# Two routed attention stages: ranks and projections moved behind the level steps

**Profiler page.** The page is one execution under the profiler, slowest core; times in us unless marked ns, Lnnn a source line. Parts: engine busy times, 40 slices in busy tenths (PEclk is TensorE's granted clock), DMA queues, the critical chain, the costliest instruction groups (busy, mean ns, idle before and its releaser), DMA issues.

```text
span 195.9 us, 3914 instructions; the slowest of 8 cores (192.9 to 195.9 us)
## 1 busy us (share of the span) xinstructions
PE 172.7 (88%) x1534; PEld 107.0 (55%) x1534; DVE 126.6 (65%) x459; ACT 72.8 (37%) x182; POOL 21.8 (11%) x60
## 2 busy tenths in 40 slices
PE   0899889998999888898988999899999988889983
PEld 0586627683746344375753555458474634436842
DVE  0457799458999999654447624014899999964241
ACT  2745410455635440025035434431563544000440
POOL 7040320000010100132010000000001010013030
PEclk9999999999999999999999999999999999995899
DMA  6994000000000000000000000000000000000000
GB/s 159 247 334 176 5 0 3 0 0 5 0 0 5 0 3 0 0 3 0 0 2 0 5 0 0 3 0 0 0 0 3 3 2 3 0 0 0 5 0 27
DMA packets 1427, 4.87 MB, mean 25 GB/s; under 512 B 128, under 2 KB 896, under 8 KB 1280
## 3 DMA queue, kind: packets, MB, share of 16 engines
q1 hardware_dynamic: 1264, 4.42, 7.6%
q10 hardware_dynamic: 144, 0.20, 0.4%
HBM read 4.49 MB, written 0.13 MB: 24 GB/s over the span
## 4 chain that ended last, share of the span: by engine, by line
DVE 44%; PE 41%; issue 6%; ACT 5%; DMA 2%; POOL 0%; SPq 0%; DVEq 0%; ACTq 0%
DVE r_part L1110 15%; PE bank L281 7%; DVE r_part L1105 6%; PE bank L1276 4%; PE bank L1293 4%; DVE g_mx L1063 4%; PE bank L1251 3%; PE bank L286 3%; DMA c_sb<-c_dram 2%; PE bank L296 2%; ACT h_p L1015 2%; PE bank L867 1%; PE bank L845 1%; DVE g_oT L1070 1%; DVE a_mx L1402 1%
## 5 line engine op out<-in xcount | busy, mean ns | idle before, releaser
L281 PE MATMUL bank<-c_sb 128*128 128x256 f32 x118 | 32.8, 409 | 5.2 <-DMA c_sb<-c_dram 4.8
L1110 DVE TENSOR_SCALAR_CACHE_REDUCE r_part<-r_down,r_level 2x256 f32<-2x256 f32 x72 | 33.6, 466 | 2.6 <-ACT r_down L944 0.2
L286 PE MATMUL bank<-identb 128*128 128x512 bf16 x86 | 27.5, 398 | 4.2 <-DVE r_part L1105 1.2
L281 PEld LDWEIGHTS bank<-c_sb 128*128 128x128 f32 x118 | 21.2, 200 | 9.5 <-DMA c_sb<-c_dram 4.8
L286 PEld LDWEIGHTS bank<-identb 128*128 128x128 bf16 x86 | 6.9, 99 | 17.9 <-DVE r_part L1110 5.0
L1402 DVE TENSOR_REDUCE a_mx<-bank 128x2 f32<-128x512 f32 x16 | 10.3, 685 | 7.7 <-PE bank L1251 7.7
L1346 ACT ACTIVATE wide<-bank 128x512 f32<-128x512 f32 x16 | 9.0, 597 | 12.8 <-PE bank L1280 12.8
L1105 DVE SCALAR_TENSOR_TENSOR r_part<-r_e,r_level,c_sb 2x256 f32<-2x256 f32 x22 | 10.4, 472 | 0.7
L1276 PE MATMUL bank<-l_a,a_km 64*128 64x256 f32 x64 | 9.6, 389 | 0.7 <-ACT a_mT L1340 0.7
L1251 PE MATMUL bank<-a_km,l_a 64*128 64x512 f32 x32 | 9.7, 630 | 0.5 <-DVE a_km L1398 0.5
L1034 POOL TENSOR_TENSOR g_mb<-g_mx,c_sb 128x8 bf16<-128x8 f32 x4 | 1.4, 360 | 73.2 <-DVE g_mx L1063 73.2
(11 more groups left out here) (276 smaller groups left out, 315.7 us busy)
## 6 DMA issues: line engine op xcount, KB each, us to landing
w_sb<-w_dram SPq DMA_DIRECT2D x1, 2244.5 KB, 15.1
c_sb<-c_dram SPq DMA_DIRECT2D x1, 917.0 KB, 7.6
w_sb<-w_dram SPq DMA_DIRECT2D x1, 385.0 KB, 15.6
w_sb<-w_dram SPq DMA_DIRECT2D x1, 384.5 KB, 9.1
w_sb<-w_dram ACTq DMA_DIRECT2D x1, 193.0 KB, 3.6
c_sb<-c_dram SPq DMA_DIRECT2D x1, 129.0 KB, 3.5
x<-x_dram SPq DMA_DIRECT2D x1, 128.0 KB, 3.8
out_dram<-x SPq DMA_DIRECT2D x1, 128.0 KB, 2.0
```

The source lines that it names most:

```text
L281: pe.matmul(to[:, 0:T], ident, c_sb[:, 0:T], start=True, stop=True)
L286: pe.matmul(to[:, :], identb[:], identb[:].unsqueeze(1).to_broadcast([P, 4, P]), start=True, stop=True)
L1110: ins = dve.tensor_scalar(r_part[:], r_down[:, lap - 1, :], level, 0.0, ALU.min, ALU.add, accum_out=new_level)
```

**Starting point.**

| | value |
|---|---|
| median of 3 runs | 197.52 us |
| span of the profiled execution, slowest core | 195.9 us |
| spans of the 8 cores | 192.9 to 195.9 us |
| granted TensorE clock, mean of a core | 0.980 to 0.998 |
| busy PE, DVE, ACT, POOL | 172.7, 126.6, 72.8, 21.8 us |
| first block of level steps ends, first routed stage | 62.77 us |
| VectorE then reduces a maximum | 62.91 to 63.85 us |
| VectorE takes the first block's level | 63.77 us |
| first and second routed stage, last level step ends | 79.72 us, 172.91 us |
| first routed stage, first write of its output | 96.82 us |
| share of the chain that ended last: DVE, PE | 44%, 41% |

**Task.**

```
s = x @ routing_token                      # one row of 256 for queries, one for keys
for _ in range(50):
    a = logk - logsumexp(s + bb)
    bb = -relu(s + a)
scores = exp(s + a + bb)
sel_scores, sel_idx = top_k(scores, num_tokens)     # 64 queries, 128 keys
...
xq, ctx = rms(x[sel_q], gamma), rms(x[sel_kv], gamma)
q, k, v = xq @ Wq.T, ctx @ Wk.T, (ctx @ Wv.T) * scores_kv
attn = softmax(q @ concat(null_k, k).T * SCALE)
o = attn @ concat(null_v, v)
out = o @ Wout.T                           # scattered back to the picked tokens
```

**Modification.**

- Ranks: with the scores copied, TensorE forms all 256x256 differences of scores (a two-row matmul against rows of ones), adds a tiny bf16 term that settles ties, and ScalarE takes the sign with its row sums. This is done in the first block of level steps, ahead of the third and fourth score groups of the local attention and of the transposed maxima, which wait for the signs.
- Masks in columns: the exponentials of the shifted scores, and of the scores shifted by the underflow bound, are laid in columns (4 small matmuls) during the second block. Behind the last level step a matmul spreads the level to all partitions, one comparison gives the clipped and underflowed tokens, small bf16 matmuls count them, and four small VectorE operations turn the counts and sign sums into ranks.
- All 256 tokens are projected to queries and keys during the second block, with weights multiplied by gamma once on GpSimd. Behind the ranks, one-hot matmuls pick columns of those projections.
- Values: keys' values are still projected from gathered tokens. The null value is subtracted from every value, and its product with the output weights (made once, during the second gated layer) is added in the output projection. The probabilities are normalised before they are transposed, and the output is formed already turned.
- The last block's logarithm, its two products before it, and the key tile are gone.

```diff
+        def heavy_bias_tensor(pe, made):
+
+            pe.wait_ge(route_loaded, 16)
+            for n in range(PAIRS):
+                at = W_AT["h_o"][0] + n * D
+                ins = pe.matmul(bank[1][0:1, 0:D], w("null_vT")[:, n:n + 1], w_sb[:, at:at + D], start=n == 0, stop=n == PAIRS - 1)
+            ins.then_inc(made["made_psum"], 1)
...
+            pe.wait_ge(*S("stacked", 1))
+            for r in range(ROUTES):
+                for h in range(HALVES):
+                    pe.matmul(bank[DIFF_AT[r]][:, h * T:(h + 1) * T], r_own[:, h * P:(h + 1) * P], r_other[:, r, :],
+                              start=True, stop=False, skip_group_check=True)
+                    ins = pe.matmul(bank[DIFF_AT[r]][:, h * T:(h + 1) * T], identb[:], before[:, h * T:(h + 1) * T],
+                                    start=False, stop=True, skip_group_check=True)
+                ins.then_inc(S["diff_psum"], 1)
 
             pe.wait_ge(*S("mx", 1))
             scores(2)
             pe.wait_ge(*S("mx", 2))
             scores(3)
+            pe.wait_ge(*S("signs", 4))
...
-            for n in range(12, 15):
-                beat(1, n)
+            pe.wait_ge(*S("under", 1))
+            for k, row in enumerate((r_z, r_under)):
+                for h in range(HALVES):
+                    at = (k * HALVES + h) * ROUTES
+                    ins = pe.matmul(bank[ECOLS_AT][:, at:at + ROUTES], row[:, h * P:(h + 1) * P], c("pick", ROUTES),
+                                    start=True, stop=True, skip_group_check=True)
+            ins.then_inc(S["ecols_psum"], 1)
+            pe.wait_ge(normed, 3)
+            for part in range(2):
+                for h in range(HALVES):
+                    pe.matmul(bank[ALL_AT[2 * part + h]][:, :], yT_now[:, h * P:(h + 1) * P],
+                              h_wqk[:, part * H * DH:(part + 1) * H * DH], start=True, stop=True).then_inc(S["all_psum"], 1)
+
             pe.wait_ge(*S("oT", 2))
+            pe.wait_ge(*S("ec", 1))
             project_out(0)
             project_out(1).then_inc(S["out_psum"], 1)
+            pe.wait_ge(*S("rec", 2))
+            for n, (first, of) in enumerate(((earlier, each), (each, each))):
+                to = HALVES * ROUTES + n * ROUTES
+                pe.matmul(bank[RANKS_AT][:, to:2 * HALVES * ROUTES], first, of[:, 0:(HALVES - n) * ROUTES],
+                          start=n == 0, stop=False, skip_group_check=True)
             for n in range(18, STEPS + 1):
                 beat(1, n)
 
-            pe.wait_ge(*S("two", BLOCKS))
+            pe.wait_ge(*S("all_sb", 1))
+            pe.matmul(bank[LEVEL_AT][:, 0:ROUTES], r_level[(STEPS + 1) % 2][:].to_broadcast([ROUTES, P]), c("pick", ROUTES),
+                      start=True, stop=True, skip_group_check=True).then_inc(S["lb"], 1)
             pulse(pe, bank[7], 1)
-            pe.wait_ge(*S("ln", BLOCKS))
+            pe.wait_ge(*S("above", 1))
+            for k, (within, whole) in enumerate(((earlier, (1, 0)), (later, (0, 1)))):
+                at = k * HALVES * ROUTES
+                pe.matmul(bank[RANKS_AT][:, at:at + HALVES * ROUTES], within, r_above[:, k, :, :], start=False, stop=False,
+                          skip_group_check=True)
+                to, of = whole
+                ins = pe.matmul(bank[RANKS_AT][:, at + to * ROUTES:at + (to + 1) * ROUTES], each, r_above[:, k, of, :],
+                                start=False, stop=True, skip_group_check=True)
+            ins.then_inc(S["ranks_psum"], 1)
             pulse(pe, bank[7], 2)
-            pe.wait_ge(*S("key", 1))
-            for h in range(HALVES):
-                ins = pe.matmul(bank[1][:, h * ROUTES:(h + 1) * ROUTES], r_key[:, h * P:(h + 1) * P], c("pick", ROUTES),
-                                start=True, stop=True, skip_group_check=True)
-            ins.then_inc(S["cols_psum"], 1)
-            for r in (1, 0):
-                pe.matmul(bank[ROWS_AT[r]][:, 0:T], c("spread", ROUTES)[:, r * P:(r + 1) * P], r_key[:],
-                          start=True, stop=True, skip_group_check=True).then_inc(S["rows"], 1)
-                pulse(pe, bank[5], 3 if r else 2)
-
-            def gather(at, n):
+
+            def gather(to, of, at, slots, width):
 
                 for h in range(HALVES):
-                    ins = pe.matmul(bank[HX_AT][:, at:at + n], y[:, h, :], h_hot[:, h, at:at + n],
-                                    start=h == 0, stop=h == HALVES - 1, skip_group_check=True)
-                ins.then_inc(S["hx_psum"], 1)
-
-            def selected_values(half):
-                at = W_AT["h_v"][0] + half * T
-                pe.matmul(bank[HV_AT[half]][:, 0:T], h_xT[:, 0:NKV], w_sb[:, at:at + T],
-                          start=True, stop=True, skip_group_check=True).then_inc(S["hv_psum"], 1)
-
-            pe.wait_ge(*S("hot", 1))
-            gather(0, NKV)
-            keep_warm(pe, bank[5], 1)
-            pe.wait_ge(*S("hx", 1))
-            for t in range(PAIRS):
-                at = W_AT["h_k"][0] + t * P
-                ins = pe.matmul(bank[HK_AT[t // 2]][:, t % 2 * NKV:(t % 2 + 1) * NKV], w_sb[:, at:at + P], h_xT[:, 0:NKV],
-                                start=True, stop=True, skip_group_check=True)
-                if t % 2:
-                    ins.then_inc(S["hk_psum"], 1)
-            pe.wait_ge(*S("hot", 2))
-            gather(NKV, NQ)
+                    pe.wait_ge(*S("hot", of + h + 1))
+                    for t in range(PAIRS):
+                        n = t * len(to) // PAIRS
+                        a = (t - n * PAIRS // len(to)) * width
+                        ins = pe.matmul(bank[to[n]][:, a:a + width], h_all[:, h, at + t * P:at + (t + 1) * P],
+                                        h_hot[:, h, slots:slots + width], start=h + a == 0, stop=h == HALVES - 1, skip_group_check=True)
+                return ins
+
+            pe.wait_ge(*S("all_sb", 4))
+            gather((HQ_AT,), 0, 0, NKV, NQ).then_inc(S["gathered"], 1)
+            gather(HK_AT, 2, H * DH, 0, NKV).then_inc(S["gathered"], 1)
+            pe.wait_ge(*S("out_sb", 1))
+            for h in range(HALVES):
+                ins = pe.matmul(bank[HX_AT][:, 0:NKV], y[:, h, :], h_hot[:, h, 0:NKV], start=h == 0, stop=h == HALVES - 1)
+            ins.then_inc(S["gathered"], 1)
             pe.wait_ge(*S("wv", 1))
-            pe.wait_ge(*S("cols", 1))
-            for h in range(HALVES):
-                ins = pe.matmul(bank[1][:, 8:9], h_hot[:, h, 0:NKV], h_wv[:, h:h + 1], start=h == 0, stop=h == HALVES - 1)
+            for h in range(HALVES):
+                ins = pe.matmul(bank[RANKS_AT][:, 16:17], h_hot[:, h, 0:NKV], h_wv[:, h:h + 1], start=h == 0, stop=h == HALVES - 1)
             ins.then_inc(S["w_psum"], 1)
...
-            for u in range(2):
-                pe.wait_ge(*S("hq", u + 1))
-                for j in range(2):
+            for j in range(2):
+                for u in range(2):
                     for cc in range(2):
                         rows = slice(j * DH, (j + 1) * DH)
                         ins = pe.matmul(bank[6 + j][cc * NQ:(cc + 1) * NQ, u * T:u * T + NKV + 1], h_q[rows, 2 * u + cc, :],
                                         h_k[rows, 2 * u + cc, :], start=True, stop=True, skip_group_check=True)
-                    if u:
-                        ins.then_inc(S["hs_psum"], 1)
-            keep_warm(pe, bank[2], 1)
-            selected_values(1)
+                ins.then_inc(S["hs_psum"], 1)
...
+            pe.matmul(bank[HV_AT][:, :], h_xT[:], w_sb[:, at:at + H * DH], start=True, stop=True).then_inc(S["hv_psum"], 1)
+            pe.wait_ge(*S("hp", 2))
+            pulse(pe, bank[HO_AT], 1)
             for j in range(2):
...
                 for u in range(2):
...
+                    pe.wait_ge(*S("hpn", 2 * j + u + 1))
+                    ins = pe.transpose(bank[PT_AT[j]][:, u * P:(u + 1) * P], h_pn[:, 2 * j + u, :], ident)
                 ins.then_inc(S["hpT_psum"], 1)
...
+            pulse(pe, bank[7], 1)
+            pe.wait_ge(*S("hv", 1))
             pe.wait_ge(*S("hpT", 2))
...
+            for j in range(2):
                 for cc in range(2):
...
+                    for t in range(2):
+                        head = 4 * t + 2 * cc + j
+                        ins = pe.matmul(bank[HO_AT][t * DH:(t + 1) * DH, (2 * j + cc) * NQ:(2 * j + cc + 1) * NQ],
+                                        h_v[:, head * DH:(head + 1) * DH], h_pT[:, 2 * j + t, cc * NQ:(cc + 1) * NQ],
+                                        start=True, stop=True, skip_group_check=True)
             ins.then_inc(S["ho_psum"], 1)
-            keep_warm(pe, bank[1], 2)
...
-                ins = pe.transpose(bank[2][:, j * P:(j + 1) * P], h_o[:, 2 * j:2 * j + 2, :].rearrange("p t d -> p (t d)"), ident)
...
-            keep_warm(pe, bank[1], 1)
+            keep_warm(pe, bank[7], 1)
             pe.wait_ge(*S("hoT", 1))
             for j in range(2):
                 for cc in range(2):
```

(139 more changed lines are left out.)

132 lines of the change are left out of this document (60 added, 72 removed), and 2 rows, old and new, of the table ROUTE_SEMS.

**Predicted.** Each routed stage was taken as bound by VectorE's dependent level steps, then a serial chain over all engines. Savings of 3.2 us less a 1.4 us stall give 1.8 us per stage, 3.6 in all: 193.8 us, range 190.8 to 196.8.

**After the run.** Slower: a run takes 2.4% more time than it did.

The changed kernel takes 202.74 us (median of 5 runs, 200.69 to 203.14) against 197.52 us (five runs of the kernel before, 197.19 to 197.82). The ratio to the kernel before is 1.0241, 95% interval 1.0214 to 1.0268. 193.8 us had been forecast.

What follows compares the result with a forecast made beforehand.

Steps and rivals of the forecast that it cites:

- The stall of VectorE at the end of the first block: First block of each routed stage: VectorE waits for the block's logarithm behind late local-attention exponentials, costing about 1.4 us per stage.
- The low clock: Second stage, last level step to score matmuls: 11.9 us instead of 9.0 at low granted clock, expected to stay in part.
- From the last level step to the scores: Each routed stage, last level step to score matmuls: 9.0 us becomes 7.0 us, saving 2.0 us per stage.
- The picking: Behind the ranks in each routed stage: sixteen picking matmuls at 0.29 us each, about 4.5 us.
- Behind the scores: After each stage's score matmuls: rescaling and later transposes go, normalising and a bias matmul come in, net gain 1.2 us.
- The all-token projections beside the second block: Second block of level steps in each routed stage: the projections of all tokens fit beside it.

**Why the prediction was wrong.**

The main cause of the 2.4%: the score differences and signs were put into the first block of level steps, ahead of work on which the block's end depends. Without them the kernel took 196.3 us instead of 202.74, ratio 0.9934 instead of 1.0241. What delays the block's end is their time on TensorE and the low clock behind it; the sign passes on ScalarE ended before TensorE was through with the score groups that follow (62.04 against 63.3 us).

- **The stall of VectorE at the end of the first block was mis-sized; this is the step that failed.** The prediction had 1.4 us per stage, from 2 us of TensorE work. It had the mechanism: late exponentials, a logarithm wanted at once, VectorE waiting. Measured from the first projection of the local attention to the level, it is 3.64 us on the slowest core (15.47 to 19.11 us), VectorE idle for 3.22 us of it. In the second stage it is 3.61 us (141.50 to 156.96 before, 145.57 to 164.64 after). Three parts by the runs: 0.94 us is there with full-row matmuls in the same place; 1.18 us more is the alternation of matmuls over 4 and over 128 rows, 3.36 us of work instead of 2.17; 1.52 us is the low clock right behind it (19.11 us on the slowest core, 17.59 us on the one core that kept its clock). The prediction priced four-row matmuls at the rate of full-row ones in an unbroken stream, and gave the clock no part here. With the four-row matmuls put together, and the 128-row ones behind them, 0.63 us of the 1.18 came back at full clock; then the signs on ScalarE held up the block.
- **The low clock.** The prediction took it as a part of the second stage that would stay there. On the slowest core it left that place: from the last level step to the score matmuls the second stage now takes 7.21 us (180.57 to 187.78), where it had taken 11.9. It appeared at the end of the differences, on seven of eight cores in each stage, on the slowest core right behind them at 61.2 us and again from 156 us on. (The profiles of the kernels with the bias moved, and with the values scaled later, both with the same alternation, have it on six and five cores in the first stage and on eight and five in the second.) With the 4-row and the 128-row matmuls grouped it was three of eight cores in the first stage and none in the second; with full-row operands in the differences none in either, and the kernel took 199.39 us. So the fall in this place goes with the few-row matmuls and their alternation, by one profiled execution of each kernel. A second kind of low stretch does not. In four of five executions of the changed kernel a core had a mean clock of about 0.963. No trace shows these executions, but that of the kernel with the bias matmuls moved has such a core (0.964), and on it a third stretch, at 0.50 from about 96 to 103 us. From the value products of the first routed stage to the next layer's transposes that core took 9.57 us, against 6.58 us on the slowest core of the profiled changed kernel. With full-row differences, and with grouped ones, some cores had 0.961 to 0.964 too, and no core of the kernels without differences did (0.979 at least). This speaks for the added TensorE work and not for the rows alone, but it is not shown; why it falls on which core stays open.
- **The bias matmuls were left out of the sum.** The change text has them in the second gated layer; they stand there in the chain with 0.97 us. With them moved behind that layer's last matmul the routed stage began 0.65 us earlier; the kernel took 201.33 us, ratio 1.0197, with an interval that overlaps that of the changed kernel.
- **From the last level step to the scores: right, a little high.** 2.0 us were forecast; at full clock the stretch fell from 8.98 to 7.22 us (85.43 to 92.65), 1.76 us. The picking took 3.81 us as one piece against 4.5 forecast, but the spreading of the level began only 0.68 us behind the last level step, once seven unread pulses were through.
- **Behind the scores nothing was won; this is the second term that missed.** 1.2 us per stage were forecast; from the score matmuls to the first write it went from 8.12 to 8.23 us. The rescaling and transposes behind the values are gone, but the value matmul (0.88 us), the scaling of all values (0.75 us) and the normalising now stand one after the other in the chain ahead of the last transposes. The prediction named the normalising without a price, and neither the value matmul nor the scaling. With the normalising moved ahead of the scaling the value matmul left the chain and the stretch was 7.85 us.
- **The all-token projections beside the second block: right for the level steps.** From the first block's level to the last level step it took 15.95 us before and 15.91 us after. As far as the chain shows they cost only by the pulses that they pushed behind the last step.

The sum for the profiled execution: the first stage loses 3.64 and wins 1.76 us, less 0.11 behind the scores; the second loses 3.61 and wins 4.66 us, most of it low clock that left, less 0.11; the bias adds 0.97. That is 2.0 us. The slowest core also reached the last matmuls of the second gated layer 1.15 us later than before (42.03 against 40.88 us), with a landing of constants of 4.01 instead of 3.54 us and more low-clock matmuls in the first layer. That transfer has 129.0 KB in both kernels, and over the cores it took 3.13 to 3.73 us before and 3.22 to 4.01 us after, so most of this looks like scatter among cores; the weight transfer behind it grew from 2244.5 to 2375.5 KB, and whether that has a part stays open. Together 3.2 us, and the spans differ by 3.0 us. With the differences and signs left out and the bias moved, the kernel took 194.99 us, ratio 0.9866.

**What to carry to other kernels.**

An engine can be free beside a long chain and still have a deadline in it: before work is put beside a chain, find where the chain waits for that engine next, and take the slack there, not the engine's idle time. Price a small matmul from a row of the same number of rows and the same neighbours; four 4-row and four 128-row matmuls took 3.36 us in alternation and 2.47 us grouped, so group them. Look also at what the chain meets next: only 0.63 us of that gain arrived. Fillers that were counted per step of a chain become a delay once real work pushes them behind the chain's end.

**What the runs showed of the hardware.**

- Alternating fp32 matmuls over 4 rows with bf16 matmuls over 128 rows took 0.84 us for one of each at a granted clock of 1.00; grouped, 0.62 us (2.47 for four); with all operands over 128 rows, 0.54 us.
- The granted clock fell from 1.00 to 0.50 at the end of 3.4 us of such alternation, in which the trace has no idle time on TensorE (3.40 us busy of 3.40 on the slowest core), on seven of eight cores in each stage; with all operands over 128 rows it fell on none.
- GpSimd needed 1.13 us for a subtraction and minimum over 2x256 with a per-row operand, and VectorE 0.34 us for nearly the same operation over 2x257. The two rows of the changed kernel's timeline:

```profile
70.06 0.34 DVE L1162 TENSOR_SCALAR r_z<-r_s,r_base 2x257 f32<-2x257 f32 x1
...
70.77 1.13 POOL L1105 TENSOR_SCALAR r_under<-r_s,r_under_base 2x256 f32<-2x256 f32 x1
```
